# One stage for the first expert combination and the second graph layer's table, with expert results stored weighted

## The edit

The normalised rows of the first expert layer go to a table of 258 columns instead of 256; `pick_slots` writes the row's two routing weights into the last two. A block gathers 1032 bytes per row. In `run_experts` VectorE works out the weight of each row's pick, halves the gathered row, and stores (result + bias) x weight + half of the normalised row. A gather now waits for `res_made` of four blocks before, where it waited for `turned` of four blocks before. VectorE's loop is written out for both expert layers. The combination is then a plain sum of two read-backs, and is in one stage with the table, without loops: the weights of the products are loaded with their rows and columns in the order of the features, so that the rows need not be taken apart; both products are one product of 512 columns, with full 128 x 256 halves of the weights in place of 128 x 128 ones; ScalarE does the second normalisation and scales both products by the node's attribute. `edge_table` is no longer called.

```diff
--- before.py
+++ after.py
@@ -1023,6 +1023,10 @@
         self.place = sb("place", [128, self.blocks], I32)
         self.bias = sb("bias", [128, n, D])
         self.block_expert = sb("block_expert", [128, self.blocks], I32)
+        if picks == 2:
+            self.wide = D + 2
+            self.rows = nc.dram_tensor(f"{name}_rows", [N, self.wide], F32, kind="Internal").ap()
+            self.pick1 = sb("pick1", [128, self.blocks])
         self.results = nc.dram_tensor(f"{name}_results", [picks * N + self.blocks * TOK, D], F32, kind="Internal").ap()
 
...
@@ -1085,6 +1090,11 @@
         def _(sp):
             for e in range(n):
                 sp.dma_start(m.bias[:, e, :], bias_dram[e:e + 1, :].rearrange("o d -> (o d)").partition_broadcast(128)).then_inc(bias_in, 16)
+            if m.picks == 2:
+                with nc.allow_non_contiguous_dma(reason="3125 pairs of words, once"):
+                    sp.dma_start(m.rows[:, D:D + 2].rearrange("(t p) q -> p t q", p=P),
+                                 m.prob[0:P, :].rearrange("p (t q) -> p t q", q=2)).then_inc(prob_stored, 16)
+                sp.wait_ge(prob_stored, 16)
             sp.wait_ge(bias_in, 16 * n)
 
         @block.vector
@@ -1157,6 +1167,8 @@
             dve.wait_ge(placed, cols)
             chain(dve.tensor_copy(token_f[:, :], ps_token[:, :]))
             chain(dve.tensor_scalar(empty[:, :], token_f[:, :], 0.0, None, ALU.is_equal))
+            if m.picks == 2:
+                chain(dve.tensor_scalar(m.pick1[:, :], token_f[:, :], float(N), None, ALU.is_gt))
             chain(dve.tensor_scalar(late[:, :], token_f[:, :], float(N), float(-N), ALU.is_gt, ALU.mult))
             chain(dve.scalar_tensor_tensor(late[:, :], token_f[:, :], -1.0, late[:, :], ALU.add, ALU.add))
...
@@ -1298,36 +1311,47 @@
             if beta is not None:
                 dve.tensor_tensor(k.x_sb[0:P, :, :], k.x_sb[0:P, :, :], beta[0:P, :].unsqueeze(1).to_broadcast([P, T, D]), ALU.add)
 
-            def finish(n, i, s, b, slot_used=True):
-                e = dve.value_load(m.block_expert[0:1, ds(n, 1)], min_val=0, max_val=m.n - 1)
+            def finish(n):
+                s, b = n % S, n % 2
+                e = dve.value_load(m.block_expert[0:1, n:n + 1], min_val=0, max_val=m.n - 1)
                 dve.wait_ge(res_sum, n + 1)
-
-                if slot_used:
-                    dve.wait_ge(stored[s % S], i * 16 - (16 if s < 0 else 0))
-                dve.tensor_tensor(res[s % S][:, :], ps_r[b][:, :], row(m.bias, e, parts=128), ALU.add).then_inc(res_made, 1)
-
-            def turn(i, first=False, second=False):
-                for s in range(S):
-                    n, b = i * S + s, s % 2
-
+                if n >= S:
+                    dve.wait_ge(stored[s], 16 * (n // S))
+                if m.picks == 2:
+                    dve.tensor_tensor(res[s][:, :], ps_r[b][:, :], row(m.bias, e, parts=128), ALU.add).then_inc(res_biased, 1)
+                    dve.wait_ge(res_biased, n + 1)
+                    dve.wait_ge(half_made, n + 1)
+                    dve.wait_ge(weight_step, 2 * n + 2)
+                    dve.scalar_tensor_tensor(res[s][:, :], res[s][:, :], weight[:, b, 1:2], half[b][:, :], ALU.mult, ALU.add).then_inc(res_made, 1)
+                else:
+                    dve.tensor_tensor(res[s][:, :], ps_r[b][:, :], row(m.bias, e, parts=128), ALU.add).then_inc(res_made, 1)
+
+            def weigh(n):
+                s, b = n % S, n % 2
+                if n >= 2:
+                    dve.wait_ge(res_made, n - 1)
+                r = rows[s]
+                dve.scalar_tensor_tensor(weight[:, b, 0:1], r[:, D + 1:D + 2], r[:, D:D + 1], m.pick1[:, n:n + 1], ALU.subtract, ALU.mult)\
+                   .then_inc(weight_step, 1)
+                dve.tensor_scalar(half[b][:, :], r[:, 0:D], 0.5, None, ALU.mult).then_inc(half_made, 1)
+                dve.wait_ge(weight_step, 2 * n + 1)
+                dve.tensor_tensor(weight[:, b, 1:2], weight[:, b, 0:1], r[:, D:D + 1], ALU.add).then_inc(weight_step, 1)
+
+            for n in range(m.blocks + 2):
+                if n < m.blocks:
                     dve.wait_ge(turned, n + 1)
-                    dve.tensor_copy(rows_t[b][:, :, :], ps_t[b][:, :, :]).then_inc(kept, 1)
-                    if not first or s >= 2:
-                        finish(n - 2, i, s - 2, b, slot_used=not first and not (second and s < 2))
-
-            turn(0, first=True)
-            turn(1, second=True)
-            with dve.Fori(2, turns) as i:
-                turn(i)
-            finish(m.blocks - 2, turns - 1, S - 2, 0)
-            finish(m.blocks - 1, turns - 1, S - 1, 1)
+                    dve.tensor_copy(rows_t[n % 2][:, :, :], ps_t[n % 2][:, :, :]).then_inc(kept, 1)
+                if n >= 2:
+                    finish(n - 2)
+                if m.picks == 2 and n < m.blocks:
+                    weigh(n)
 
         @block.gpsimd
         def _(pool):
             def fetch(n):
                 if n >= S:
-                    pool.wait_ge(turned, n - S + 1)
-                pool.indirect_dma_start(rows[n % S][:, :], None, k.xn_dram,
+                    pool.wait_ge(res_made if m.picks == 2 else turned, n - S + 1)
+                pool.indirect_dma_start(rows[n % S][:, :], None, m.rows if m.picks == 2 else k.xn_dram,
                                         bass.IndirectOffsetOnAxis(ap=m.token[:, n:n + 1].bitcast(U32), axis=0)).then_inc(rows_in[n % S], 16)
 
@@ -1361,13 +1385,13 @@
     chain(dve.tensor_scalar(down, k.iota[0:P, 0:n], -1.0, float(n), ALU.mult, ALU.add))
 
 
-def store_rows(sp, k, spread, stored, gate):
+def store_rows(sp, k, table, spread, stored, gate):
 
 
     with sp.Fori(0, NG) as i:
         sp.wait_ge(spread, i * G + G)
         pass_on(sp, gate)
-        sp.dma_start(k.xn_dram[ds(i * W, W), :].rearrange("(j p) d -> p j d", p=P), k.xn_sb[0:P, ds(i * G, G), :]).then_inc(stored, 16)
+        sp.dma_start(table[ds(i * W, W), 0:D].rearrange("(j p) d -> p j d", p=P), k.xn_sb[0:P, ds(i * G, G), :]).then_inc(stored, 16)
     sp.wait_ge(stored, 16 * NG)
 
...
-def combine_first(nc, k, m):
...
-def edge_table(nc, k):
+def combine_table(nc, k, m):
+    TB, XB, YB = 3, 4, 3
     with Phase(nc, "table") as ph:
+        got = [ph.sb(f"got{i}", [128, 2, G, D]) for i in range(NG)]
+        raw = ph.sb("raw", [128, 2, 2, D])
+        w = ph.sb("w", [128, 2, 2, D])
...
+        xs = [ph.sb(f"xs{b}", [128, G, D]) for b in range(2)]
+        x_t = [ph.sb(f"x_t{b}", [128, 2, P]) for b in range(XB)]
+        ys = [ph.sb(f"ys{b}", [128, G, 2, D]) for b in range(2)]
+        ps_t = [ph.ps(f"t{b}", [128, 2, 128]) for b in range(TB)]
+        ps_ys = [ph.ps(f"ys{b}", [128, 2, D]) for b in range(YB)]
...
         block = ph.ctx.enter_context(nc.Block())
+        pieces = []
+        for which, (w0, w1) in enumerate([(k.L1_gnn_lin1_w0, k.L1_gnn_lin1_w1), (k.L1_gnn_sc_w0, k.L1_gnn_sc_w1)]):
+            pieces.append((raw[0:MUL, which, 0, 0:MUL], w0))
+            for c in range(3):
+                low = len(range(c, 64, 3))
+                pieces.append((raw[64 + c:128:3, which, 0, MUL + MUL * c:MUL + MUL * (c + 1)], w1[0:low, :]))
+                pieces.append((raw[(c - 64) % 3:128:3, which, 1, MUL + MUL * c:MUL + MUL * (c + 1)], w1[low:MUL, :]))
 
         @block.gpsimd
         def _(pool):
@@ -1638,137 +1604,172 @@
 
         @block.sync
         def _(sp):
+            for i in range(NG):
+                for q in range(2):
+                    sp.dma_start(got[i][0:P, q, :, :], m.results[i * W + q * N:i * W + q * N + W, :].rearrange("(j p) d -> p j d", p=P))\
+                      .then_inc(got_in[i], 16)
+                if i == 0:
+                    sp.wait_ge(raw_zero, 1)
+                    for place, part in pieces:
+                        sp.dma_start(place, part).then_inc(raw_in, 16)
+            for i in range(NG):
+                sp.wait_ge(y_made, G * (i + 1))
+                sp.dma_start(k.y_dram[i * W:i * W + W, :].rearrange("(j p) d -> p j d", p=P), ys[i % 2][0:P, :, 0, :]).then_inc(stored[i % 2], 16)
+            for b in range(2):
+                sp.wait_ge(stored[b], 16 * len(range(b, NG, 2)))
 
         @block.vector
         def _(dve):
+            def sum_picks(i):
+                dve.wait_ge(got_in[i], 32)
+                z = got[i][0:P, 0, :, :]
+                dve.tensor_tensor(z, z, got[i][0:P, 1, :, :], ALU.add).then_inc(z_made, 1)
+                dve.wait_ge(z_made, i + 1)
+                if i >= 1:
+                    dve.wait_ge(z_mv_done, G * i)
+                for j in range(G):
+                    dve.bn_stats(z_stats[0:P, j, :], got[i][0:P, 0, j, :]).then_inc(z_counted, 1)
+                for j in range(G):
+                    dve.wait_ge(z_counted, G * i + j + 1)
+                    dve.bn_aggr(z_mv[0:P, i % 2, j, :], z_stats[0:P, j, :]).then_inc(z_mv_done, 1)
+            def z_root(i):
+                dve.wait_ge(z_std_done, i + 1)
```

(200 more changed lines are left out.)

70 lines of the change are left out of this document (13 added, 57 removed).

## The computation

```python
def _L0_ffn_ref(x, gate_w, gate_b, w1, b1, w2, b2, gamma, beta):     # N=3125 rows, H=256, F=512, E=16 experts, K=2
    gate_logits = x @ gate_w + gate_b
    topk_vals, topk_idx = jax.lax.top_k(gate_logits, K)
    topk_w = jax.nn.softmax(topk_vals, axis=-1)
    h = jax.nn.relu(jnp.einsum('bsh,ehf->bsef', x, w1) + b1)
    expert_out = jnp.einsum('bsef,efh->bseh', h, w2) + b2
    sel = jnp.take_along_axis(expert_out, topk_idx[:, :, :, None], axis=2)
    moe = jnp.sum(topk_w[..., None] * sel, axis=2)
    y = x + moe
    return (y - mean(y)) / jnp.sqrt(var(y) + EPS) * gamma + beta

def _L1_gnn_ref(node_input, node_attr, edge_src, ...):               # MUL=64
    x0, x1 = _split(node_input)          # 64 scalars, and 64 vectors of 3 stored as (u, c)
    s0 = x0 @ sc_w0 * a * inv_mul
    s1 = jnp.einsum('nuc,uv->nvc', x1, sc_w1) * a[:, :, None] * inv_mul
    y0 = x0 @ lin1_w0 * a * inv_mul
    y1 = jnp.einsum('nuc,uv->nvc', x1, lin1_w1) * a[:, :, None] * inv_mul
    ...                                  # per edge: messages from y0[edge_src], y1[edge_src]; sums per node
    return jnp.concatenate([c_s * s0 + c_x * o0, (c_s * s1 + c_x * o1).reshape(n, 3 * MUL)], axis=1)

x = x + _L0_gnn_ref(_layernorm(x), src, dst, ...)
x = x + _L0_ffn_ref(_layernorm(x)[None], ...)[0]
x = x + _L1_gnn_ref(_layernorm(x), node_vec1, src, dst, ...)
x = x + _L1_ffn_ref(_layernorm(x)[None], ...)[0]
```

## Baseline

| what | value |
|---|---|
| median of 3 runs | 2671.52 us (2670.23 to 2672.07) |
| profiled execution, its own time | 2671.51 us |
| span in its profile | 2669.8 us |
| busy: PE, DVE, ACT, POOL | 1980.4, 1129.0, 1016.6, 1179.0 us |
| mean granted TensorE clock | 0.898 |

### One profiled run, no edit

One profiled execution on the slowest core, in us unless ns is written; L12 is line 12 of the kernel. 1 busy time (PEld: TensorE's weight loads), 2 busy tenths in 40 slices (PEclk: granted clock), 3 DMA queues, 4 the chain that ended last, 5 costly groups with the idle time before them and its releaser, 6 DMA issues. The chain is left out here.

```text
span 2669.8 us, 37700 instructions
## 1 busy us (share of the span) xinstructions
PE 1980.4 (74%) x10704; PEld 1615.1 (60%) x10704; DVE 1129.0 (42%) x2345; ACT 1016.6 (38%) x3203; POOL 1179.0 (44%) x1138
## 2 busy tenths in 40 slices
PE   0128788888869857999133988888888789979990
PEld 0015555555536647999133887777877775569990
DVE  2523333333321454222564777777777631131111
ACT  0004444434304511333133666666666454313330
POOL 0027777777740003555003777777777500012220
PEclk9989999999969757999566999999999989979995
DMA  2136766666630025999302666666666300055542
GB/s 77 72 125 207 222 207 220 219 213 213 209 85 0 16 64 191 353 349 343 114 26 76 190 189 185 186 189 190 186 188 189 111 27 25 13 159 183 177 140 100
DMA packets 267847, 415.73 MB, mean 156 GB/s; under 512 B 59719, under 2 KB 157805, under 8 KB 267242
## 3 DMA queue, kind: packets, MB, share of 16 engines
q1 hardware_dynamic: 210400, 261.18, 30.3%
q0 software_dynamic: 53760, 146.87, 18.6%
q10 hardware_dynamic: 3540, 5.96, 0.6%
HBM read 326.53 MB, written 87.38 MB: 155 GB/s over the span
## 5 line engine op out<-in xcount | busy, mean ns | idle before, releaser
L1812 POOL DMA_INDIRECT msg_got<-y_dram,pair_src x464 | 527.8, 1137 | 228.8 <-issue 135.3
L694 POOL DMA_INDIRECT sum_got<-xn_dram,pair_src x464 | 451.1, 972 | 192.9 <-issue 134.4
L1825 ACT ACTIVATE msg_scaled<-msg_plain,msg_w 128x125 f32<-128x125 f32 x1392 | 416.0, 386 | 259.2 <-DVE msg_plain L1860 244.9
L734 PE MATMUL sum_ps_sum<-sum_got,sum_onehot 128*125 128x256 f32 x928 | 266.4, 413 | 100.4 <-DMA sum_got<-xn_dram,pair_src 99.4
L734 PEld LDWEIGHTS sum_ps_sum<-sum_got,sum_onehot 128*125 128x125 f32 x928 | 180.6, 203 | 250.5 <-issue 205.4
L1330 POOL DMA_INDIRECT ffn_run_rows<-xn_dram,ffn_token x96 | 99.0, 1032 | 526.6 <-POOLq L72 494.8
L1842 PE MATMUL msg_ps_z<-msg_prod,msg_plain 128*125 128x256 f32 x928 | 246.5, 388 | 108.6 <-ACT msg_scaled L1825 60.7
L1851 PEld LDWEIGHTS msg_ps_z<-msg_prod,msg_scaled 128*125 128x125 f32 x2320 | 290.8, 188 | 13.2
L1287 ACT ACTIVATE ffn_run_hid<-ffn_run_ps_h,cols 128x128 f32<-128x128 f32 x512 | 145.9, 368 | 389.4 <-PE ffn_run_ps_h L1236 389.4
L1851 PE MATMUL msg_ps_z<-msg_prod,msg_scaled 128*125 128x128 f32 x2320 | 292.3, 273 | 0.0
L793 DVE TENSOR_TENSOR agg<-sum_ps_sum,agg 125x256 f32 x232 | 98.5, 424 | 386.1 <-PE sum_ps_sum L734 386.1
(11 more groups left out here) (288 smaller groups left out, 2390.3 us busy)
## 6 DMA issues: line engine op xcount, KB each, us to landing
ffn_run_w<-in_L_ffn_w SPq DMA_DIRECT2D x128, 512.0 KB, 6.3
msg_w<-edge_w SPq DMA_DIRECT2D x232, 260.0 KB, 3.7
edge_w<-sum_wide SPq DMA_DIRECT2D x52, 1040.0 KB, 5.0
ffn_run_w<-in_L_ffn_Wd SPq DMA_DIRECT2D x32, 1024.0 KB, 5.8
xn_dram<-xn SPq DMA_DIRECT2D x15, 625.0 KB
sum_got<-xn_dram,pair_src POOLq DMA_INDIRECT x464, 2.9
msg_got<-y_dram,pair_src POOLq DMA_INDIRECT x464, 3.7
ffn_combine_got<-ffn_results SPq DMA_DIRECT2D x10, 625.0 KB
```

Source lines behind the costliest of these rows:

```text
L694: pool.indirect_dma_start(got[:, n % RING, u, :], None, k.xn_dram, bass.IndirectOffsetOnAxis(ap=k.pair_src[:, n, u:u + 1].bitcast(U32), ax ...
L734: last = pe.matmul(ps_sum[n % ZB][0:P, :], onehot[n % OB][:, u, :], got[:, n % RING, u, :], start=(u == 0), stop=(u == KC - 1))
L1812: pool.indirect_dma_start(got[:, s % RS, c, :, :].rearrange("p k v -> p (k v)"), None, k.y_dram, bass.IndirectOffsetOnAxis(ap=k.pair_src[: ...
L1825: last = act.activation(scaled[s % MB][:, x, c, :], plain[s % MB][:, c, :], ACT.Copy, scale=w[:, s % RS, c, D + x:D + x + 1])
```

## Measured

New time over old: 1.0027, so close to no change.

| kernel | median of all its runs, us | runs | ratio to the kernel before, 95% interval |
|---|---|---|---|
| before | 2671.79 (2668.13 to 2675.89) | 12 | |
| changed | 2679.28 (2675.22 to 2683.46) | 12 | 1.0027 (1.0018 to 1.0036) |

A forecast was written before the change was run, and what follows sets the result against it. The prediction took the gather loop to bound the expert blocks and TensorE's tiles, with pauses between groups, the merged stage: 2671.5 + 30 - 8, about 2693 us, range 2652 to 2730.

The forecast's parts named there:

- The direction: Whole kernel: slower by over 0.2%, given a chance of 0.66.
- Two terms of the sum: Whole kernel: 30 us lost in the expert blocks and 8 us gained in the combination and table, added to 2671.5.
- the time of a group of five tiles in the merged stage: Combination and table: each of five groups takes 22.5 us, so that these and a store end near 1435.
- Loss in the expert blocks: Expert blocks: later gathers close a loop of 8.9 us against 7.5 over two blocks; 43 us, taken as 30.
- The lowering: Expert blocks: loss cut from 43 to 30 us, because DMA engines are less crowded when TensorE waits.
- VectorE's added work in the expert blocks costs nothing of its own: Expert blocks: VectorE itself keeps room.
- Gain of the merged stage: Combination and table: the gone barrier and second start are largely spent again, leaving 8 us gained.
- The lead: Start of the merged stage: read-back at 1297, then adding, normalising and counting twice before the first product at about 1320.
- The pause between groups: Merged stage: next root after the last scaling, five normalisations before the first kept tile; about 6 us of idle TensorE.
- some products of a group run at the lower clock: Merged stage: a tile's records and transposes take 2.9 us at full clock and about 5 at half.
- The rival, 2652 us: Whole kernel: gathers under 4 us, free expert loop, full clock ending the table 20 us earlier; over 0.2% faster had 0.27.
- The store of the routing weights hides in the stage that sorts the picks: Slot stage: the store of the routing weights is hidden there.

The follow-up runs named there:

- the three variants of the changed kernel: Changed kernel with the gather released earlier (2635.65 us), with the merged stage not overlapped (2712.32 us), or with every pair of products made twice (2719.43 us).

## Afterwards

### Why the prediction was wrong in size, and right in direction partly by luck

The prediction was 2693 us, 21.5 us slower; measured were 2679.28 us, 7.5 us slower. The mechanism of the loss was right: gathers that start later make the expert blocks wait. Two terms of the sum were mis-sized, one against the other: the loss was 13.2 us larger than forecast and the gain 32.7 us larger. The larger error, and the step that failed, is the time of a group of five tiles in the merged stage. The direction came out right partly by luck. With the gain sized as measured and the loss left at its 30 us, the same sum would have said about 11 us faster. The two measured terms leave only 2.5 us of slowing, and more than that, 3.5 us, lies in stretches that the sum held at nothing and that are not explained.

**Main cause of the outcome.** The changed kernel starts each gather of the first expert layer only when the result four blocks before is stored weighted. That puts the gather's landing on the critical path and takes the expert blocks from 249.6 to 292.8 us. With only that wait released as soon as the buffer's rows have been read, all else as changed, the kernel took 2635.65 us, 33.1 us less than the kernel before (2668.78 in that series), and the expert blocks 252.6 us; with that wait alone put into the kernel before, it took 2714.27 us. The merged combination and table give back 40.7 us, of which 32.7 are overlap. The two nearly cancel.

**Loss in the expert blocks: forecast 30 us, measured 43.2.** The gather of a block is released by a result that is made while the block two before it is transposed. The prediction summed this loop over two blocks: VectorE's two operations 0.9, landing 5.6, transposes 0.5, result product 1.9, 8.9 us in all against 7.5 before, or 43 us over the blocks. Then it lowered this to 30, since landing should quicken on emptier queues. The lowering did not come true. A turn of the loop in the changed kernel's timeline (start, length, engine, line):

```profile
start us, us, engine line op out<-in xcount [idle before <-releaser]
...
1104.54 1.03 POOL L1354 DMA_INDIRECT ffn_run_rows<-ffn_rows,ffn_token  x1 [2.18 <-DVE ffn_run_res L1325]
...
1109.96 0.44 PE L1275 MATMUL ffn_run_ps_t<-ident,ffn_run_rows 128*128 128x128 f32 x2 [0.54 <-DMA ffn_run_rows<-ffn_rows,ffn_token]
...
1110.23 1.89 PE L1262 MATMUL ffn_run_ps_r<-ffn_run_w,ffn_run_hid 128*128 128x256 f32 x8
...
1112.27 0.42 DVE L1321 TENSOR_TENSOR ffn_run_res<-ffn_run_ps_r,ffn_bias 128x256 f32<-128x256 f32 x1 [1.41 <-PE ffn_run_ps_r L1262]
...
1112.73 0.48 DVE L1325 SCALAR_TENSOR_TENSOR ffn_run_res<-ffn_run_res,ffn_run_weight,ffn_run_half 128x256 f32<-128x256 f32 x1
...
1113.48 1.03 POOL L1354 DMA_INDIRECT ffn_run_rows<-ffn_rows,ffn_token  x1 [2.17 <-DVE ffn_run_res L1325]
```

The gather starts at 1104.54; the transposes that it feeds begin at 1109.96, after 0.54 us of waiting for it; the product behind them ends at 1112.12, bias and weighting at 1113.21. The weighting releases the next gather of this chain, which starts at 1113.48: a turn of 8.94 us for two blocks. The forecast of 30 us implies a turn of about 8.5 us and so a landing of 5.2. Where TensorE waited for rows (37 of blocks 9 to 60), it took 5.4 us in the mean from the gather's start to the transposes, while the DMA engines' busy share went from 1.01 to 0.88. The rest of the turn is 3.5 us, where the sum had 3.3: the result product starts 0.27 us after the transposes, not 0.5, but 0.46 us pass between the engines (0.15 before the bias, 0.04 before the weighting, 0.27 before the next gather), and these steps were not in the sum. So the undiscounted 43 us hit the measured 43.2 with small errors that cancel. GpSimd's own time for the gather is 1.03 us, so its busy time shows a fifth of the delay. The Trainium skill, page "Perfetto Trace Analysis", section "DMA Instruction — SWDGE (GPSIMD)", says that the end shown for such an instruction is when its descriptors are made, not when the data has moved. This trace agrees: 1.03 us busy, 5.3 us to landing.

**VectorE's added work in the expert blocks costs nothing of its own: right.** It more than doubles, from 22.55 to 48.60 us in 100 where the gather is released early, and a block still takes 3.75 us against 3.73.

**Gain of the merged stage: forecast 8 us, measured 40.7.** The lead was right: from the last TensorE work of the experts to the first product 43 us were forecast (1277 to 1320), and it was about 43 (1319 to 1362.1). The failed step is the 22.5 us for a group of five tiles, which the prediction built from 2.9 us per tile at full clock, about 5 at the lower one, and a pause of 6. The five groups took 75 us from the first product (1362.1 to 1437), 15 us each, pauses included. That is 7.5 us less per group and 37.5 us in all, more than the whole error of 32.7 us in this term. The tile views of the changed kernel:

```profile
L1760 PE MATMUL table_ps_ys<-table_w,table_x_t x100: 591/593/1218, 1362.1 to 1436.4; 128*125 128x512 f32 x100
L1731 ACT ACTIVATE table_ys<-table_ps_ys,node_a x25: 687/687/688, 1365.8 to 1437.0; 125x512 f32<-125x512 f32 x25
```

A record lists 0.593 us at full clock. The prediction multiplied a listed mean, 0.61 us, by the four records of a tile, but records overlap. Here is the end of the second group and the start of the third in the timeline:

```profile
start us, us, engine line op out<-in xcount [idle before <-releaser]
...
1383.83 5.32 PE L1760 MATMUL table_ps_ys<-table_w,table_x_t 128*125 128x512 f32 x12
...
1389.18 0.69 ACT L1731 ACTIVATE table_ys<-table_ps_ys,node_a 125x512 f32<-125x512 f32 x1 [1.03 <-PE table_ps_ys L1760]
1389.76 0.29 ACT L1709 ACTIVATE table_x_std<-table_x_mv,eps 125x5 f32<-125x5 f32 x1
...
1390.08 0.19 DVE L1667 RECIPROCAL table_x_rstd<-table_x_std 125x5 f32<-125x5 f32 x1 [4.84 <-ACT table_x_std L1709]
...
1390.51 2.58 ACT L1716 ACTIVATE table_xs<-x_sb,table_x_shift,table_x_rstd 125x256 f32<-125x256 f32 x5 [0.27 <-DVE table_x_shift L1670]
...
1391.16 1.43 PE L1752 MATMUL table_ps_t<-ident,table_xs 125*128 125x125 f32 x6 [2.02 <-ACT table_xs L1716]
...
1392.99 0.62 ACT L1723 ACTIVATE table_x_t<-table_ps_t 128x250 f32<-128x250 f32 x2
...
1393.40 3.78 PE L1760 MATMUL table_ps_ys<-table_w,table_x_t 128*125 128x512 f32 x4 [0.81 <-ACT table_x_t L1723]
```

Twelve records take 5.32 us, 0.44 each (the granted clock was 1.00 from 1385 to 1390), so a tile costs about 2.1 us at full clock with its 0.4 us of transposes, not 2.9. The kernel before already showed this: the 416 records of 512 columns in the edge stage had a mean of 610 ns but together 219.4 us busy, 0.53 each, and the prediction itself used the divided figure (15.0 us / 64) for the 256-column records. With each product made twice, 100 more records cost 40.0 us. The Trainium skill, page "TensorE: Matmul & The Clock Gate", section "Step-by-step: what each phase is for", says that the drain of one product overlaps the filling of the next, so that the gap between starts is set by the columns alone. The trace agrees that they overlap: 0.59 us listed, 0.43 to 0.44 us from start to start. The size differs: the section gives about 0.216 us between products of 512 columns at 2.4 GHz, and each of the two records of a 32-bit product took twice that here.

The pause between groups was also taken too long. The last scaling starts at 1389.18, the first kept tile at 1392.99 and its product at 1393.40, some 4 us of TensorE without products, where 6 were forecast; the mechanism (roots behind the last scaling, five normalisations before the first kept tile) is as forecast. So of the 7.5 us per group some 4 lie in the overlapping records, 0.8 in each of five tiles, and 2 in the pause; most of the rest is that five groups have only four pauses. The forecast that some products of a group run at the lower clock was right: in that timeline four records from 1393.40, behind the pause, take 3.78 us, 0.95 each, the granted clock was 0.54 from 1395 to 1400, and the mean granted clock was 0.76 from 1360 to 1380 and 0.77 from 1380 to 1400, with both levels (0.50 and 1.00) in windows of 5 us.

**What the merge is worth: overlap, more than the gone barrier.** With ScalarE and TensorE held back until VectorE had finished all groups, the stage took 145.7 us against 113.0. So running the combination beside the products is worth 32.7 us. All else is worth 8.0, net of the doubled columns: the gone barrier and second start, the separate weight loads, taking the rows apart, and the weighting, which moved into the expert blocks (on VectorE, 50 operations that were busy for 20.6 us gave way to 5 additions with 7.4). No run splits these 8.0 us. That the forecast too was 8 us is chance: it meant the whole stage, with the overlap in it.

**The rival, 2652 us.** It joined an expert loop that costs nothing, with landings under 4 us, to a table that ends 20 us earlier because TensorE holds full clock. The first half did not happen: landings were 5.3 us in the median, 3.9 at the least. The second came twice as large, though the clock was not held.

**The store of the routing weights hides in the stage that sorts the picks: right.** The expert blocks began at 1031.9 us, against 1032.6.

**Left over.** The message stage, which follows and whose code is the same, took 4.5 us more (645.5 to 650.0 us between the first and last sum). It took 648.9 us in the kernel before with only the moved wait, and 649.6, 646.6 and 654.3 us in the three variants of the changed kernel. Its scatter is as large as the difference, so it is not put down to the change; whether a part of it is stays open.

### What to carry to other kernels

When a buffer is released by a later event, close the loop: sum every step from the release through the landing of the refill to the event itself, divide by the blocks in it, compare with the present pace, and do not discount the landing without a row that shows it shorter. Count the hand-offs between engines too, here 0.46 us of 8.94. Release a gather's buffer when its last reader is done, not when the result derived from it is. Cost a run of matmuls by busy time divided by count, or better from start to start, never by the mean of a record; and cost a merged stage by what may then run side by side, which here was worth four times all else that the merge brought.

### What the runs showed that was not expected

The loop that waits for gathers is not only slower but less even. The same expert code took 292.8, 302.2 and 291.1 us in three profiles (4.38, 4.61 and 4.43 us per block), and 298.3 us with less VectorE work in it; where TensorE sets the pace it took 249.6 and 252.6 us. The timelines show which part of the loop varies. Where TensorE waited for rows, it took 5.4, 5.7 and 5.4 us in the mean from the gather's start to the transposes in those three profiles, and 6.1 with the wait alone in the kernel before. The way back, from the transposes to the start of the gather two blocks on, took 3.53 us in the median in all three, and 3.01 with the wait alone. These add to turns of 8.9, 9.3, 8.9 and 9.1 us, half of which is close to the time of a block. So a late landing goes straight into the pace, and the sum of the engines' own steps stays the same; why landings differ between executions of one code is open. Listed landings stayed at 5.6, 5.3 and 5.6 us in the median with the DMA engines busy 1.01, 0.88 or 0.87 of the time (0.87: the wait alone, 1100 to 1200 us), so the emptier queues brought the rows sooner by 0.3 us at best.
